# First expert block: three high halves written by a second Gelu, and the sorting of later blocks moved one block later

## The diff under test

In block 0, for the chunks 1, 3 and 5, ScalarE applies Gelu twice to the same PSUM bank: first straight into the float16 high half, then into the float32 buffer as before. VectorE makes no cast for these three chunks, and waits for the direct write instead. The copies that sort block j+2 during block j (three slots behind chunks 0, 2 and 4) become copies that sort block j+1 during block j, from block 1 on, three slots behind each of the chunks 0, 1 and 2; block 0 has none.

```diff
+        hid_direct = sem("hid_direct")
...
+        DIRECT = ((0, 1), (0, 3), (0, 5))
...
             def gelu(j, m, e):
+                if (j, m) == DIRECT[0]:
+                    act.wait_ge(hid_padded, 1)
                 act.wait_ge(hid_done, j * FM + m + 1)
                 if j > 0 or m >= 2:
                     act.wait_ge(hid_low, j * FM + (m - 1))
+                if (j, m) in DIRECT:
+                    act.activation(hid_hl[:, j % 2, 0, m, 0:BW], gelu_ps[m][:, 0:BW], ACT.Gelu,
+                                   bias=b1_sb[:, at(e * FM + m, 1)], scale=1.0 / SPLIT).then_inc(hid_direct, 1)
                 act.activation(hid[m % 2][:], gelu_ps[m][:, 0:BW], ACT.Gelu, bias=b1_sb[:, at(e * FM + m, 1)],
                                scale=1.0 / SPLIT).then_inc(gelu_done, 1)
...
             for j in range(BLOCKS):
                 for m in range(FM):
                     gelu(j, m, e[j])
-                    if m % 2 == 0 and j + 2 < BLOCKS:
-                        to = (j + 2) * BI + m // 2 * TI
+                    if m < BT and 1 <= j < BLOCKS - 1:
+                        to = (j + 1) * BI + m * TI
                         sort(range(to, to + TI))
...
                 hh, hl = (hid_hl[:, j % 2, k, m, 0:BW] for k in range(2))
                 dve.wait_ge(gelu_done, j * FM + (m + 1))
-                dve.tensor_copy(hh, hid[m % 2][:]).then_inc(hid_high, 1)
-                dve.wait_ge(hid_high, j * FM + (m + 1))
+                if (j, m) in DIRECT:
+                    dve.wait_ge(hid_direct, DIRECT.index((j, m)) + 1)
+                else:
+                    copied = j * FM + m + 1 - sum(d < (j, m) for d in DIRECT)
+                    dve.tensor_copy(hh, hid[m % 2][:]).then_inc(hid_high, 1)
+                    dve.wait_ge(hid_high, copied)
                 dve.tensor_tensor(hl, hid[m % 2][:], hh, ALU.subtract).then_inc(hid_low, 1)
```

## The program it belongs to

```python
def _L0_ffn_ref(x, Wg, W1, b1, W2, b2):
    B, T, H, F, E = (128, 32, 192, 768, 3)
    scores = jax.nn.softmax(jnp.mean(x, axis=1) @ Wg.T, axis=-1)
    _, idx = jax.lax.top_k(scores, 1)
    sel = idx[:, 0]
    h = jax.nn.gelu(jnp.einsum('bth,ehf->betf', x, W1) + b1[None, :, None, :], approximate=False)
    y = jnp.einsum('betf,efh->beth', h, W2) + b2[None, :, None, :]
    w = scores * jax.nn.one_hot(sel, E, dtype=scores.dtype)
    out = jnp.einsum('beth,be->bth', y, w)
    return out
...
h = h + _L0_ffn_ref(_layernorm(h, axis=-1), ...)
```

## The kernel as it stood

| | |
|---|---|
| median of 3 runs | 288.95 us (288.87 to 288.98) |
| the profiled execution, its own time | 289.48 us |
| span of the profile | 287.5 us |
| PE busy | 275.7 us (96%) |
| DVE busy | 231.0 us (80%) |
| ACT busy | 146.6 us (51%) |
| POOL busy | 177.8 us (62%) |
| chain that ended last | PE 51%, DVE 27%, ACT 10%, issue 9% |

### Its profile

How to read it: one execution, slowest core, us unless ns; L and a number is a source line. 1 busy time by engine, 2 the same in 40 slices (tenths; PEclk the granted TensorE clock), 3 DMA queues, 4 the chain that set the end, 5 groups by cost and what they waited for, 6 DMA issues and landing times.

```text
span 287.5 us, 9274 instructions
## 1 busy us (share of the span) xinstructions
PE 275.7 (96%) x3414; PEld 225.8 (79%) x3414; DVE 231.0 (80%) x548; ACT 146.6 (51%) x334; POOL 177.8 (62%) x216
## 2 busy tenths in 40 slices
PE   8999899999999999999999999999979999999995
PEld 3778779897989888897989777854658888788785
DVE  0196849898989989797989897856888979989982
ACT  0155273848476565657484625314665556554330
POOL 0234454757677675957575725321588898988991
PEclk9999999999999999999999999999999999999999
DMA  5799403030301113030000010000012222222222
GB/s 190 237 408 371 138 3 121 3 120 1 115 10 53 70 16 108 2 121 5 24 2 26 2 25 2 23 21 0 12 49 72 62 62 62 64 72 68 58 57 64
DMA packets 13148, 21.00 MB, mean 73 GB/s; under 512 B 4106, under 2 KB 10582, under 8 KB 12850
## 3 DMA queue, kind: packets, MB, share of 16 engines
q1 hardware_dynamic: 9672, 17.56, 18.3%
q0 software_dynamic: 2160, 2.39, 3.6%
q10 hardware_dynamic: 1274, 0.48, 0.7%
HBM read 16.09 MB, written 4.31 MB: 71 GB/s over the span
## 4 chain that ended last, share of the span: by engine, by line
PE 51%; DVE 27%; ACT 10%; issue 9%; DVEq 1%; ACTq 0%; POOL 0%; POOLq 0%
PE turn_ps L962 6%; PE att_ps L962 5%; PE score_ps L682 5%; PE work_ps L948 4%; PE score_ps L948 4%; PE att_ps L792 4%; DVE row_max L1059 4%; ACT k_x L544 4%; PE work_ps L741 4%; PE score_ps L762 3%; DVE v_bd L1049 3%; DVE row_sum L1071 3%; PE work_ps L691 3%; DVE early L1270 2%; DVE prob L1064 2%
## 5 line engine op out<-in xcount | busy, mean ns | idle before, releaser
L414 POOL TENSOR_TENSOR prob<-prob,inv_sum 128x444 f32<-128x444 f32 x32 | 29.8, 932 | 43.8 <-DVE inv_sum L1076 43.8
L489 POOL DMA_INDIRECT staged<-h_rows,row_i x27 | 34.1, 1264 | 8.3 <-issue 6.9
L549 ACT ACTIVATE prob<-prob 128x444 f32<-128x444 f32 x32 | 18.4, 573 | 40.5 <-DVE prob L1064 40.5
L1272 DVE TENSOR_TENSOR early<-hid,early 128x333 f16<-128x333 f32 x54 | 34.4, 637 | 1.9
L1270 DVE CAST early<-hid 128x333 f16<-128x333 f32 x54 | 29.1, 538 | 5.7 <-ACT hid L658 5.1
L741 PE MATMUL work_ps<-qkv_hl,xn_room 128*128 128x192 f16 x320 | 30.1, 246 | 0.0
L704 PE MATMUL work_ps<-tok_hl,x_room 128*128 128x192 f16 x324 | 29.7, 246 | 0.0
L962 PE MATMUL turn_ps<-w_hl,early 128*128 x252 | 26.0, 247 | 2.2 <-DVE early L1272 1.4
L704 PEld LDWEIGHTS work_ps<-tok_hl,x_room 128*128 128x128 f16 x324 | 27.3, 98 | 0.1
L741 PEld LDWEIGHTS work_ps<-qkv_hl,xn_room 128*128 128x128 f16 x320 | 26.1, 98 | 1.4 <-issue 0.2
L962 PEld LDWEIGHTS turn_ps<-w_hl,early 128*128 128x128 f16 x252 | 20.7, 98 | 6.8 <-issue 2.8
(11 more groups left out here) (136 smaller groups left out, 593.4 us busy)
## 6 DMA issues: line engine op xcount, KB each, us to landing
early<-in_x SPq DMA_DIRECT2D x11, 666.0 KB, 4.2
staged<-in_w SPq DMA_DIRECT2D x1, 2304.0 KB
out<-staged SPq DMA_DIRECT2D x75, 30.0 KB
staged<-in_w SPq DMA_DIRECT2D x1, 1728.0 KB
h_rows<-h SPq DMA_DIRECT2D x10, 144.0 KB
early<-in_tok_w SPq DMA_DIRECT2D x1, 576.0 KB, 4.4
early<-in_w_in SPq DMA_DIRECT2D x1, 576.0 KB, 4.1
staged<-h_rows,row_i POOLq DMA_INDIRECT x27, 3.6
```

Of the source, the lines that this page charges most:

```text
L414: pool.tensor_tensor(pr, pr, inv_sum[i % 2][:].unsqueeze(2).broadcast_to([128, HEADS, TOK]), ALU.mult).then_inc(prob_ready, 1)
L489: pool.indirect_dma_start(h_slot[:, t, :], None, h_rows[:], bass.IndirectOffsetOnAxis(ap=row_i[:, t:t + 1], axis=0), bounds_check=ROWS - 1 ...
L1272: dve.tensor_tensor(hl, hid[m % 2][:], hh, ALU.subtract).then_inc(hid_low, 1)
```

## On the chip

The edit hardly moved the run time (-0.35%).

The changed kernel takes 288.28 us (median of 20 runs, 287.78 to 289.25) where the kernel before takes 289.52 us in the same comparison (median of 20, 288.87 to 290.49). The ratio is 0.9965, 95% interval [0.9954, 0.9976], so 0.69 to 1.33 us faster on 289 us. The forecast was 287.9 us between 287.1 and 288.8.

What follows compares the result with a forecast made beforehand. The prediction took TensorE's early waits in the expert blocks, 1.92 us, as all that could be won. Its terms, -1.3 + 0.1 + 0.2, summed to -1.0 us, giving 287.9 us, between 287.1 and 288.8.

Steps and rivals of the forecast that it cites:

- the later blocks: Expert blocks after the first: takes some 0.2 us later behind two sorts in a row, mostly absorbed, adding 0.2 us in all.
- the first term: First expert block: TensorE's first two waits for VectorE's low halves nearly vanish, about -1.3 us.
- three places: TensorE idles 0.33 and 1.06 us before the first output tile's second half, 0.53 us before output tile 2.
- the first two waits: TensorE's 0.33 and 1.06 us for low halves before the first output tile's second half, 1.39 us, nearly vanish.
- The last low half of the first block: VectorE's last low half in the first expert block, put near 209.3 instead of 210.74 us.
- the three terms: Low-half waits in the first block -1.3 us, wait for the first take +0.1 us, later blocks +0.2 us.
- VectorE's three missing casts: In the first expert block VectorE loses three casts of 0.34 us or more, about 1.0 us.
- the wait before the third tile: TensorE's 0.53 us wait for the first take stays in part; chunk 2's Gelu behind two sorts adds 0.1 us.
- the ceiling: TensorE's three early waits in the expert blocks, 1.92 us in all; no more than this can be won.

## Looking back

### Why the forecast came out right, and where its steps did not

**The main cause.** The change made the kernel faster because the copies that sort block 2 left ScalarE's queue in the first expert block. With this move alone the kernel takes 288.26 us at a ratio of 0.9967 to the kernel before, and the changed kernel has 0.9965; counted from the first hidden matmul the last take (VectorE taking an output tile out of PSUM) starts at 81.18 and 81.17 us, before the change at 82.62. The order that the move gives to the sorts of the later blocks is not what brings it: with those sorts behind chunks 0, 2 and 4 of their block, as before the change, the ratio is 0.9970. In the kernel before, each of three sorts put 0.96 to 1.26 us between two Gelus, the float16 high and low halves that VectorE makes for the second layer came late, and TensorE waited 0.33 and 1.06 us for low halves; after the change one wait of 0.29 us is left there.

**Right: the bottleneck and the first term.** The prediction said that TensorE waits 1.92 us in three places early in the expert blocks, that the first two waits, 1.39 us, nearly vanish for -1.3 us, and that the gain reaches the end. They fell to 0.29 us, the first output tile ended 1.26 us earlier, and the end moved by a ratio of 0.9965, about 1.0 us on 289 us, against 1.0 forecast. The last low half of the first block, forecast 7.2 us after the first hidden matmul, came after 7.4 us. That the sum fits so closely is in part luck: in the traces the three terms are about -1.26, +0.16 and -0.34 us, where the prediction had -1.3, +0.1 and +0.2, so that the end moves by 1.45 us there.

**Wrong: what the second Gelu is for.** The prediction counted VectorE's three missing casts, about 1.0 us, as part of the gain. With the direct writes alone (the second Gelu that writes three high halves in place of these casts, the sorts where they were) the kernel takes 289.21 us at a ratio of 0.9997, no change: VectorE's subtraction then waits up to 0.99 us for ScalarE. On top of the moved sorts the direct writes make the first tile end at 8.00 instead of 8.37 us, and the wait before the third tile is then 0.69 instead of 0.32 us. Work was taken from an engine that waited for the one that it was given to.

**Right size, wrong reason: the wait before the third tile.** The forecast was +0.1 us, as the Gelu ahead of the first take stands behind two sorts in a row; it measured +0.16 us (0.53 to 0.69). With a chunk put between the sorts the wait stayed at 0.68 us and the first take started at 11.83 instead of 11.84 us. With GpSimd's gathers, multiplications and additions left out it fell to 0.32 us, and the third tile started 0.73 us earlier. So GpSimd holds 0.37 us of it; that ScalarE's order makes up the rest was not tried.

**Wrong sign: the later blocks.** The prediction added 0.2 us, because takes would come late behind the sorts in a row. The traces have the third tile 1.11 us earlier and the last take 1.45 us earlier, so the later blocks gave 0.34 us more. VectorE's mean cast fell there from 538 to 436 ns, and takes now wait for GpSimd, 5.8 us in ten waits, which cost TensorE a single wait of 0.33 us. That the casts are long because of GpSimd is shown: with its gathers, multiplications and additions left out they take 337 ns after the change and 336 ns before it, and the last take then moves by 0.67 us instead of 1.45; the other 0.78 us is there only when GpSimd works. Nor did two sorts in a row cost anything in these traces: with a chunk between them the first 21 takes start within 0.11 us of the changed kernel's, and the last one 0.63 us later. Of the 1.45 us only 0.61 stands in waits of TensorE that the view names (1.92 us before, 1.31 after). Why VectorE's casts fell more favourably after the change was not tried by itself; a VectorE that starts again each time behind GpSimd's addition is a guess. How far a single trace stands for all executions is open too: 1.45 us between two traces is more than the 0.69 to 1.33 us of the timed runs.

**Not foreseen: the ceiling.** The prediction took the three waits, 1.92 us, for all that could be won. Without GpSimd's gathers, multiplications and additions in the expert blocks the changed kernel takes 286.71 us, and its last take starts at 79.75 us, 1.42 us before that of the full one and 2.87 us before that of the kernel before. Nor is it the number of GpSimd's operations that counts: with its 27 multiplications by the gate left out the kernel took 292.01 us (ratio 1.0079 to the kernel before). Its gathers then came every 2.1 us instead of 2.8 us or more, VectorE's subtractions grew from 622 to 692 ns and its casts from 436 to 517 ns, and TensorE waited 3.7 us in all. Why they grew is open; it was not the issue of gathers for the subtractions, as those beside a gather alone kept to 0.51 us in both kernels.

The Trainium skill, SBUF — State Buffer, "Who interferes with whom", says that VectorE and GpSimd share one pair of SBUF ports as an exclusive lock, that copies and casts can need it, and that an operation with two SBUF inputs contends with GpSimd's reads. The traces agree that these operations take longer beside GpSimd: the same cast takes 0.34 us with GpSimd idle and up to 1.04 us beside it; the same subtraction, which reads two inputs from SBUF, takes 0.51 us with GpSimd idle, and in the changed kernel 0.51 us beside the issue of a gather and 0.69 to 0.75 us beside a multiplication or an addition; takes that read one input from PSUM stay at 0.41 us. That a lock is the mechanism, no run here shows.

### What to carry to other kernels

When two parts of a change both shorten the same early stage, time each alone: here one brought everything, the other nothing, since the stage's limit was the queue of the engine to which the second part added work. Moving deferrable work out of the stage in which the pipeline fills is worth what the bottleneck engine waits there, and in the full stages it cost nothing that these runs show, on an engine that was busy for about half of the time. Before a helper engine is relieved, look at what it does beside others: leaving operations out can make the rest slower, as here, and waits that looked like a limit (5.8 us of takes behind GpSimd) may cost the bottleneck almost nothing (0.33 us).

### What was unexpected of the hardware

- VectorE's cast of 128x333 from float32 to float16 took between 0.31 and 1.04 us, with a mean of 336 or 337 ns when GpSimd was idle and 434 to 538 ns beside it; the subtraction had 508 ns and 622 to 692 ns, and up to 1.32 us.
- In the changed kernel the subtraction took 0.69 to 0.75 us beside GpSimd's multiplications and additions (31 of 54), and 0.51 us beside the issue of a gather alone (23).
- Leaving out GpSimd's 27 multiplications by the gate, 0.57 us each and 15.4 us in all, made the kernel slower, 292.01 us against 288.28 us.
- The chain that ended last runs after the change through GpSimd for most of the expert blocks (22% of the span in the page, 0% before), though TensorE waited only 0.33 us behind the takes that waited for GpSimd, and with GpSimd's work left out the last take came only 1.42 us earlier. The page's line:

```profile
PE 32%; DVE 23%; POOL 22%; issue 11%; ACT 9%; DVEq 1%; POOLq 0%
```
